# The class tile inside the retrieval pipeline, and the feed-forward's normalising on VectorE

### What does this kernel compute?

```python
h = h + _L0_attn_ref(_layernorm(h), ...)   # cumulative memory, retrieved per token:
#   mem = cumsum(key_phasor * V); total = real(mem * conj(query_phasor)).sum(planes) ...
#   total -> layer norm -> @ out_w + out_b
h = h + _L0_ffn_ref(_layernorm(h), ...)

def _L0_ffn_ref(x, ...):
    weights = (x @ wr + br)[..., 0]
    k = int(0.5 * s); kk = k - 1                 # 2047 of 4097 tokens
    _, idx = jax.lax.top_k(weights, k)
    sel_idx = idx[:, :kk]
    sel = x[sel_idx]
    y = gelu(sel @ w1 + b1) @ w2 + b2
    y = y * weights[sel_idx]
    return zeros.at[sel_idx].set(y) + x
```

### What was edited?

The class tile becomes step -1 of the one pipeline. VectorE normalises the feed-forward's next unit, one row group each behind the low parts 2, 3, 5 and 6 of the first product. The low parts of w2 are made on GpSimd at the start of the feed-forward rather than in retrieval. The routing's jobs move, the sums of those in the first product go to the second product's bank, and the transposes are handed over one half at a time.

```diff
@@ retrieval @@
-            for s in range(1 + LAGS):
-                step(0, CLS, s, 1, None, s % 4)
-            for s in range(2 * LAGS):
-                step(1, 0, s, NPAIR, 0, s % 4)
+            for s in range(-1, 2 * LAGS):
+                step(1, s, NPAIR, 0, s % 4)
...
-            return not isinstance(s, int) or 0 <= s - lag < n
+            return not isinstance(s, int) or -1 <= s - lag < n
...
+                        after(pool, o_ready, no - 2)
+                        if isinstance(s, int) and s == 3:
+                            pool.wait_ge(cls_kept, 2)
...
-                    if LOW_FROM <= s < LOW_FROM + SPLIT_STEPS:
+                    if LOW_FROM <= s < LOW_FROM + SPLIT_STEPS // 2:
                         split(s - LOW_FROM)
@@ feed_forward @@
-        JOBS = {(0, 4): 0, (0, 7): 1, (0, HALF_WAY): 2, (0, LATE): 3, (1, 1): 4, (1, 4): 5, (1, 7): 6, (1, HALF_WAY): 7, (1, LATE): 8, (2, 1): 9, (2, 7): 10}
+        JOBS = {(0, 5): 0, (0, FC): 1, (0, HALF_WAY): 2, (0, LATE): 3, (1, 2): 4, (1, 5): 5, (1, FC): 6, (1, HALF_WAY): 7, (1, LATE): 8, (2, 2): 9, (2, HALF_WAY): 10}
...
+        def bank_of(k):
+
+            return ps_t0 if any(j == k and at[1] in (HALF_WAY, LATE) for at, j in JOBS.items()) else ps_y[1]
@@ feed_forward, GpSimd @@
+                for k in range(FC):
+                    part = slice(KC * FH + k * DIM, KC * FH + (k + 1) * DIM)
+                    n = nc.gpsimd.tensor_tensor(g["ffn_hl"][:, LO, part], g["ffn_raw"][:, part], high(g["ffn_hl"][:, HI, part]), ALU.subtract)
+                n.then_inc(w2_split, 1)
                 for u in range(UNITS):
-                    if u + 1 < UNITS:
-                        normalise(u + 1, 1 - u % 2)
@@ feed_forward, VectorE @@
+                def normalise(u, m, i):
+
+                    if i == 0:
+                        dve.wait_ge(rstd_ready, u + 1)
+                        dve.wait_ge(xt_ready, u * KC)
+                    n = nc.vector.tensor_scalar(xn[:, i, :], hc[:, m, i, :], ln_agg[:, i, 0:1], ln_rstd[:, i:i + 1], ALU.subtract, ALU.mult)
+                    if i == UNIT - 1:
+                        n.then_inc(xn_ready, 1)
...
-                        if u == 2 and 2 <= c < 5:
-                            find["rows"](c - 2)
+                        if u == 2 and c in (3, 5, 7):
+                            find["rows"](c // 2 - 1)
                         route((u, c + 1))
                         low_hid(u, c)
                         if exists(u + 1):
                             if c == 0:
                                 scale(u + 1)
                                 base_factors(u + 1)
+                            elif c in (2, 3, 5, 6):
+                                normalise(u + 1, 1 - m, (2, 3, 5, 6).index(c))
                     if exists(u + 1):
                         low_xt(u + 1)
                         weigh(u + 1, 1 - m)
+                    if u == PACK // UNIT - 2:
+                        route((u, HALF_WAY))
                     if exists(u + 2):
                         statistics(u + 2, m)
@@ feed_forward, TensorE @@
-                    pe.wait_ge(xt_split, u + 1)
                     for c in range(FC):
+                        if c == 2:
+                            after(pe, res_ready, u * HC)
                         route((u, c))
                         if c >= RING:
                             pe.wait_ge(gelu_done, u * FC + c + 1 - RING)
                         for k in range(KC):
+                            if c == 0:
+                                pe.wait_ge(xt_split, u * KC + k + 1)
...
                         after(pe, res_ready, (u - 1) * HC + c + 1)
+                        if c == 0:
+                            route((u, FC))
+                        else:
+                            after(pe, f["sums_read"], jobs_until(u, True))
                         for i in range(2):
+                            if first(u) and c == 0 and i == 0:
+                                pe.wait_ge(w2_split, 1)
```

More of the change, by code:

```diff
@@ L995, in order @@
         def order(eng, step, extra=None):
-            for s in range(1 + LAGS):
-                step(0, CLS, s, 1, None, s % 4)
-            for s in range(2 * LAGS):
-                step(1, 0, s, NPAIR, 0, s % 4)
+            for s in range(-1, 2 * LAGS):
+                step(1, s, NPAIR, 0, s % 4)
             with eng.Fori(2 * LAGS // 4, TPB // 4) as r:
                 for i in range(4):
-                    step(1, 0, r * 4 + i, NPAIR, 0, i)
+                    step(1, r * 4 + i, NPAIR, 0, i)
             for s in range(TPB, NPAIR + LAGS):
-                step(1, 0, s, NPAIR, 1 if s < NPAIR else B, s % 4)
+                step(1, s, NPAIR, 1 if s < NPAIR else B, s % 4)
                 if extra:
@@ L1012, in cls_state, with is_cls, tile_of @@
         def cls_state(s, b):
-            return b is not None and isinstance(s, int) and s < NPAIR and s % TPB == 2
+            return isinstance(s, int) and 0 <= s < NPAIR and s % TPB == 2
         def live(s, lag, n):
-            return not isinstance(s, int) or 0 <= s - lag < n
-        def two_before(no, t):
-            return no if isinstance(t, int) and t == 0 else no - 1
+            return not isinstance(s, int) or -1 <= s - lag < n
+        def is_cls(t):
+            return isinstance(t, int) and t < 0
+        def tile_of(t):
+            return CLS if is_cls(t) else t
         with nc.Block() as block:
@@ L1061, in wide, with step @@
                     return column.unsqueeze(2).to_broadcast([P, 2, KF // 2])
-                def step(n0, t0, s, n, b, q):
+                def step(n0, s, n, b, q):
                     if live(s, 0, n):
-                        no, t = n0 + s, t0 + s
+                        no, t = n0 + s, tile_of(s)
                         tile = trig[:, bass.ds(t, 1), :, :].rearrange("p a c f -> p (a c) f")
[L1067 to L1075, removed]
+                        pos = post[:, bass.ds(TPB if is_cls(s) else s - b * TPB, 1), :, :].rearrange("p a c f -> p (a c f)")
+                        after(pool, o_ready, no - 2)
+                        if isinstance(s, int) and s == 3:
+                            pool.wait_ge(cls_kept, 2)
                         fk = kq[:, q, 0, 0:KF].rearrange("p (c f) -> p c f", c=2)
@@ L1101, in _ @@
             def _(pe):
-                job = route_tensor(nc, pe, g, f, g["bank"][7])
+                job = route_tensor(nc, pe, g, f, lambda k: g["bank"][7])
                 def route(s):
@@ L1131, in step @@
                         no, t = n0 + s - 2, s - 2
-                        v = V[:, bass.ds((t0 + t) * DIM, DIM)]
+                        v = V[:, bass.ds(tile_of(t) * DIM, DIM)]
                         pe.wait_ge(masked_ready, no + 1)
-                        after(pe, y_ready, two_before(no, t))
+                        after(pe, y_ready, no - 1)
                         nc.tensor.matmul(ps_o[m][:, 0:DIM], masked[:, m, :], v, start=True, stop=False)
-                        if b is not None:
+                        if not is_cls(t):
                             pe.wait_ge(state_copied, states(t, b))
-                        nc.tensor.matmul(ps_o[m][:, 0:DIM], kq_t[:, m, 1, :], st[:, m if b is not None else 1, :],
+                        nc.tensor.matmul(ps_o[m][:, 0:DIM], kq_t[:, m, 1, :], st[:, m, :],
                                          start=False, stop=True).then_inc(o_ready, 1)
-                        if b is not None:
+                        if not is_cls(t):
                             nc.tensor.matmul(ps_state[0:LT, 0:DIM], kq[:, (q - 2) % 4, 0, 0:LT], v, start=False, stop=False,
@@ L1176, in step @@
                         act.wait_ge(kqt_ready, no + 1)
-                        after(act, o_ready, two_before(no, s))
+                        after(act, o_ready, no - 1)
                         nc.scalar.activation(kq_t[:, m, :, :], ps_kq[:, 0:2 * P].rearrange("p (c n) -> p c n", c=2), ACT.Copy).then_inc(kqt_copied, 1)
@@ L1181, in step @@
                         act.wait_ge(o_ready, no + 1)
-                        after(act, yt_ready, two_before(no, t))
-                        after(act, raw_done, two_before(no, t))
+                        after(act, yt_ready, no - 1)
+                        after(act, raw_done, no - 1)
                         nc.scalar.activation(y[:, m, :], ps_o[m][:, 0:DIM], ACT.Copy).then_inc(y_ready, 1)
-                        if b is not None:
+                        if not is_cls(t):
                             act.wait_ge(state_ready, states(t, b) + 1)
@@ L1190, in step @@
                         act.wait_ge(agg_done, no + 1)
-                        after(act, rstd_done, two_before(no, t))
+                        after(act, rstd_done, no - 1)
                         nc.scalar.activation(ln_std[:, 1 - m:2 - m], ln_agg[:, 1 - m, 1:2], ACT.Sqrt, bias=g["eps"][:, :]).then_inc(std_done, 1)
                         act.wait_ge(yt_ready, no + 1)
```

(86 more changed lines are left out.)

### Where does the old version spend its time?

The page is one execution under the profiler, slowest core; times in us unless marked ns, Lnnn a source line. Parts: engine busy times, 40 slices in busy tenths (PEclk is TensorE's granted clock), DMA queues, the critical chain, the costliest instruction groups (busy, mean ns, idle before and its releaser), DMA issues. The chain is left out here.

```text
span 1080.2 us, 29595 instructions
## 1 busy us (share of the span) xinstructions
PE 994.9 (92%) x10661; PEld 870.3 (81%) x10661; DVE 743.3 (69%) x2085; ACT 624.2 (58%) x1571; POOL 534.1 (49%) x870
## 2 busy tenths in 40 slices
PE   6899999999869999999999859999998599799996
PEld 5678888888659999999999738888887488688885
DVE  6999999999736866666666635666887787644442
ACT  5667777777644455555554535555655466566651
POOL 4678888888762222222222123433565345655531
PEclk9999999999989999999999859999999799899998
DMA  7111101110000000000000000113312222122100
GB/s 213 32 32 32 29 29 29 29 33 13 3 2 2 2 0 0 0 0 0 0 0 1 1 12 21 58 39 118 118 40 79 78 80 79 59 84 83 45 25 19
DMA packets 44227, 41.01 MB, mean 38 GB/s; under 512 B 4948, under 2 KB 41464, under 8 KB 44152
## 3 DMA queue, kind: packets, MB, share of 16 engines
q1 hardware_dynamic: 41080, 31.63, 9.1%
q0 software_dynamic: 3072, 8.39, 2.5%
HBM read 19.04 MB, written 20.98 MB: 37 GB/s over the span
## 5 line engine op out<-in xcount | busy, mean ns | idle before, releaser
L751 ACT ACTIVATE hid<-bank,enc_b 128x256 f32<-128x256 f32 (+1 forms) x231 | 109.3, 473 | 58.6 <-PE bank L90 58.6
L88 PE MATMUL bank<-xn_t,enc_w 128*128 128x256 f32 (+1 forms) x462 | 132.8, 287 | 1.5 <-DVE xn_t L634 1.5
L90 PE MATMUL bank<-xn_t,enc_w 128*128 128x256 f32 (+1 forms) x462 | 129.1, 279 | 0.0
L89 PE MATMUL bank<-xn_t,enc_w 128*128 128x256 f32 (+1 forms) x462 | 129.0, 279 | 0.0
L421 POOL TENSOR_TENSOR V<-V 128x512 f32<-128x512 f32 x64 | 82.8, 1293 | 56.1 <-DVE V L342 51.5
L712 POOL TENSOR_TENSOR e_agg<-e_agg,eps 128x2 f32<-128x2 f32 (+1 forms) x33 | 9.1, 275 | 198.2 <-DVE e_agg L619 198.2
L88 PEld LDWEIGHTS bank<-xn_t,enc_w 128*128 128x128 f32 x462 | 87.4, 189 | 7.4 <-issue 5.5
L464 ACT ACTIVATE V<-bank 64x128 f32<-64x128 f32 x256 | 69.5, 272 | 39.8 <-PE bank L301 34.0
L90 PEld LDWEIGHTS bank<-xn_t,enc_w 128*128 128x128 f32 x462 | 87.6, 190 | 0.0
L89 PEld LDWEIGHTS bank<-xn_t,enc_w 128*128 128x128 f32 x462 | 87.4, 189 | 0.0
L1078 POOL TENSOR_TENSOR kq<-trig,gg 128x40 f32<-128x40 f32 (+1 forms) x65 | 18.5, 284 | 120.6 <-PE bank L1138 105.5
(11 more groups left out here) (324 smaller groups left out, 3335.4 us busy)
## 6 DMA issues: line engine op xcount, KB each, us to landing
V<-in_x_t SPq DMA_DIRECT2D x64, 128.0 KB, 2.2
rows<-h SPq DMA_DIRECT2D x16, 512.0 KB, 2.8
out<-h SPq DMA_DIRECT2D x16, 512.0 KB
ffn_raw<-in_ffn_w SPq DMA_DIRECT2D x2, 1024.0 KB, 7.7
th<-in_enc_w SPq DMA_DIRECT2D x1, 896.0 KB, 6.3
V<-in_qkv_w SPq DMA_DIRECT2D x3, 256.0 KB, 3.9
r_h<-rows,idx POOLq DMA_INDIRECT x32, 2.9
out<-f_res,idx POOLq DMA_INDIRECT x32, 2.4
```

The costliest lines, as they stand in the source:

```text
L88: nc.tensor.matmul(out, lhs[HI], rhs[HI], start=start, stop=False)
L89: nc.tensor.matmul(out, lhs[HI], rhs[LO], start=False, stop=False)
L90: return nc.tensor.matmul(out, lhs[LO], rhs[HI], start=False, stop=stop)
L751: nc.scalar.activation(hid[:, c, 0:n], ring[c % RING][:, 0:n], ACT.Gelu, bias=b1[:, c:c + 1]).then_inc(gelu_done, 1)
```

### How long did it take before?

| what | before |
| --- | --- |
| median of 3 runs | 1081.93 us |
| profiled execution, its span | 1081.95 us, 1080.2 us |
| busy PE, DVE, ACT, POOL | 994.9, 743.3, 624.2, 534.1 us |
| PE and granted clock, 851 to 862 us | 8.50 of 11 us, 0.53 |
| PE and granted clock, 923 to 931 us | 0.78 of 8 us, 0.69 |
| PE and granted clock, 931 to 936 us | 5.00 of 5 us, 0.50 |
| waits of PE in 850 to 905 us | f_xn L1675 7.3 us; th L1404 3.4 us in 2; f_xn_t L1700 2.5 us |
| waits of PE in 905 to 945 us | f_found L1505 7.2 us |
| waits of PE in 945 to 1080 us | ffn_hid L1705 0.8 us in 2 |
| f_at_row L1453 on DVE, unit 2 | three of 1.62, 1.82, 1.61 us |

### Faster or slower?

Change in run time: +1.8%.

The changed kernel takes 1103.07 us (median; 1101.49 to 1103.89), against 1082.07 us for the kernel before on the same chip: ratio 1.018, 95% interval 1.0155 to 1.0205, 21 us slower. The profiled execution took 1103.66 us with a span of 1101.9 us, 21.7 us over the span of before.

What follows compares the result with a forecast made beforehand. The prediction took TensorE to bound nearly all the time, so its idle or slow stretches count. Terms: -5.5 - 1.5 - 1 + 1.5 + 8 + 3 + 4.9 = +9.4, near 1091 us, range 1077 to 1106.

Steps and rivals of the forecast that it cites:

- The main cause: Late units' turns: the fourth normalising behind low part 6 makes the turn wait until 1011.7, 2.4 us of idle TensorE.
- the clock's term: Idle gaps of TensorE may cost clock as well and carry the time above 1100 us; not in the sum.
- 4.9 us for units 5 and 6: Feed-forward, units 5 and 6: idle TensorE at turns waiting for the fourth normalising, a loss of 4.9 us.
- the forecast's terms for the feed-forward: Start -1.5 us, unit 0 -1, unit 1 +1.5, units 2 and 3 +8, unit 4 +3, units 5 and 6 +4.9.
- Unit 0 was forecast 1 us shorter: Feed-forward, unit 0: rounds moved off the transposes' banks save 1 us.
- Unit 1 was forecast 1.5 us worse: Feed-forward, unit 1: a loss of about 1.5 us, net of a wait of before.
- Units 2 and 3 were forecast as 8 us worse together: Row comparisons delay unit 2's turn 5 us; late spots delay unit 3's third piece 3.5, turn 6.5; net 8 worse.
- The class tile's gain: Retrieval: the class tile alone holds the pipeline about 8.5 us, in the pipeline one 3.0 us step; about 5.5 us go.

### Why the direction was right and the size wrong

The forecast was a loss of 9 us, near 1091 us; the measured loss is 21 us, 1103.07 us, near the slow end of the stated range of 1077 to 1106.

The main cause was foreseen. TensorE's transposes of the next unit wait for VectorE's fourth normalising, which stands behind the low part 6; that waits for ScalarE's high part 6, which ScalarE makes behind the last gelu. (The turn is these transposes; the turn of unit k is the one made in unit k.) In units 5 and 6 this is 2.35 us of idle TensorE at each turn, forecast as 2.4, and over the seven turns 25.9 us, against 3.4 us before. With the normalising moved to the low parts 1 to 4, and the same instructions, the kernel took 1077.5 instead of 1103.1 us; with it put back on GpSimd alone, 1079.7 us. The loss is thus the place of the normalising in VectorE's order, not VectorE's load, and it is more than all of the 21 us.

The step that failed is the clock's term: it stood in the sum at nothing. The forecast put the price of a late turn at its idle time (4.9 us for units 5 and 6) and named the clock only as a risk beyond the sum. Measured from the first unit's own transposes to the end, for the same 1307 matmuls, TensorE's idle time grew by 15.4 us, where the forecast's terms for the feed-forward give 14.9 (-1.5 - 1 + 1.5 + 8 + 3 + 4.9); its busy time grew by 10.3 us, from 205.08 to 215.38, as the mean granted clock fell from 0.94 to 0.90. In the trace the granted clock falls to 0.50 around the turn of unit 6, which waited 2.35 us (0.57 on average from 1053 to 1057 us), and the eight transposes take 1.97 instead of 1.03 us. Unit 6 lost 4.1 us: 2.35 idle, and 1.8 because the same 157 matmuls kept TensorE busy for 25.8 instead of 24.05 us. With eight idle-filling matmuls ahead of each wait, the turns of units 5 and 6 came as late but the clock stayed at 1.00, and the kernel took 1093.4 us, 9.7 us less. By the profiled executions 7.1 us of that lie in the feed-forward; the rest lies ahead of it in stages that no edit touched, and two turns still ran at half clock. A gap of 2.35 us was enough for a stretch at 0.50 at the turns of units 5 and 6.

That the idle time alone came out within 0.5 us of its terms is in part luck, since two misses cancel. Unit 0 was forecast 1 us shorter, since the routing's sums leave the transposes' bank. Its turn waited 5.3 us instead of 1.9. VectorE has a round of counting ahead of low part 4 there and short routing steps between the others, so the low parts 4, 5 and 6 come late behind it and the fourth normalising starts only at 868.41 us. Unit 0 lost 0.7 us, net of 1.9 us that handing over the transposes by halves gave at its start. Unit 1 was forecast 1.5 us worse and lost 3.1: its turn waited 1.6 us more, and the same matmuls took 1.5 us longer.

Units 2 and 3 were forecast as 8 us worse together and came out 9.0 worse, by parts that differ: the turn of unit 2 waited 5.8 us (forecast 5), the third piece of unit 3's first product 3.1 for a combine (3.5), but the turn of unit 3 only 3.6 (6.5); TensorE's idle time in the two units grew by 5.2 us only, and 3.7 us of longer work for practically the same matmuls made up the difference. With the spots' sums moved ahead of unit 2's second product, unit 3 took 30.6 instead of 35.8 us and the kernel 1095.4 us, so their late place is a real second cause. Its share and that of the normalising don't add up, as part of the half clock goes with either; both moved together was not tried.

The class tile's gain was underestimated, 8.1 us by the profile for the whole of retrieval against 5.5. The forecast's working, one step of 3.0 us in place of 8.5, fits 5.4 of it: in two of the experiments' kernels, with the same retrieval, that stretch was 5.4 and 5.5 us shorter than before, in the other two 8.1 and 8.2. The rest is how long the half clock of retrieval's start lasts. In the changed kernel's profile it ends near 641 us, 0.56 from 634 to 641 and 1.00 from 641 to 648. In the kernel with the earlier normalising, which enters retrieval at the same time, it is 0.50 in both windows, as in the kernel before. In the other experiments' kernels it was 0.50 from 632 to 645 us and 1.00 from 645.3 on (normalising on GpSimd, 5.5 us gained), 0.50 from 631 to 636 and 1.00 from 636.1 on (fills, 8.2 us), and 0.50 from 632.6 to 638.1 and 1.00 from 638.2 on (spots, 8.1 us). The program there is the same, so these 2.7 us are spread between executions, and why the clock rises at one time or the other stays open.

Against this stand 4.1 us more in the unchanged stages ahead of retrieval, spread between executions that the profiled pair happens to show; kernels with the same program there reached retrieval anywhere between 631 and 635 us. The sum is 4.1 - 8.1 + 25.7 = 21.7 us of span. How the 21.0 us between the medians split over these stages is not shown, as only one execution of each kernel was profiled.

A smaller thing was missed: the moved routing jobs have a cost of their own. With the normalising on GpSimd, TensorE waited 7.4 us in six waits for VectorE's low parts in the second products, against 0.8 before. In unit 0 a round of counting stands ahead of low part 7 on VectorE and accounts for 2.3 us of it. Three more of them, 1.3 to 1.5 us each, lie in units 1 and 2 and were not there before; what brings them was not tried.

### What carries over to other kernels?

Work that one engine must finish before another's next step belongs early in that engine's order, ahead of whatever waits for a chain through a third engine: the same 28 operations made the kernel 25 us slower in one place than in another. Where TensorE is the bound, as it was here, price an idle gap as long as those of the changed kernel (2.35 to 7.42 us) as the gap and the half clock measured behind it. In these kernels the turns that waited 2.35 us or more paid both in all cases but one, 1.2 to 1.8 us of longer work in each of the units 4 to 6. A job put off to fill a hole in one engine should be checked for what stands behind it in the other engines' queues, since a gather and its statistics can hold up a combine that is ready: in the changed kernel the statistics waited 7.74 us for the gather, and the combine behind them started at 952.40 us, about 4 us after the last matmul of unit 2's second product (948.17 us, 0.28 long).

### What was not expected of the hardware?

- The clock fell after gaps as short as 2.33 us (unit 0's second product with the normalising on GpSimd, 0.50 from 870.60 to 873.90 us) and 2.35 us (the turns of units 5 and 6 in the changed kernel), and not after each longer one. In the kernel with the spots earlier, the turn of unit 3 waited 3.46 us and the clock stayed at 1.00 through the gap and the whole unit behind it (957.00 to 985.00 us). The turn of unit 4 waited 3.46 us too, and its transposes also took about 1.1 us, but the clock fell just behind them: 0.82 from 988.46 to 990.46 us, 0.50 from there to 992.46. So here the duration of the first instructions behind a gap didn't tell whether the clock would fall. Single waits of 0.3 to 1.9 us at the turns brought no half clock; two waits of 1.40 and 1.51 us with 1.2 us of work between them did, in unit 2 of the kernel with the normalising on GpSimd (0.50 from 929 us on).
- Extra matmuls whose results are thrown away made a kernel 9.7 us faster, though every turn came as late behind the work ahead of it.
- The four normalisings of a unit took 5.10 us on GpSimd in unit 5 of the kernel before and 9.89 us in unit 2, where VectorE made its three row comparisons beside them; on VectorE one took 0.41 us. The three comparisons took 5.05 us together, and the normalising 4.8 us longer beside them. No run here isolates what made it longer.
